# A LoRA and quantized-update linear kernel: the first stage with a permuted contraction, a new order, direct copies of G, and small splits made by GpSimd

## The chip, the core and the metric

One core of one Trainium2 chip runs the program. The metric is the device time of one execution in microseconds (us). TensorE multiplies matrices, VectorE and ScalarE do elementwise work, GpSimd (POOL in the profile) does elementwise work in SBUF and issues DMAs, SyncE issues DMAs. The engines run side by side and wait for each other by semaphores; each takes its own instructions in program order.

## The reference

```python
def _L0_cond_ref(x, A, B, adapter_ids):          # rank 16, SCALING 1
    B_req = B[adapter_ids]; A_req = A[adapter_ids]
    Bx = jnp.einsum('bni,bri->bnr', x, B_req)
    return jnp.einsum('bnr,bor->bno', Bx, A_req)
def _L1_cond_ref(x, weight, bias, scale, wq, wscale, wzp, bq, bscale, bzp):
    dW = jnp.einsum('i,ijk->jk', scale * wscale, wq) + jnp.dot(scale, wzp)
    db = jnp.einsum('i,ij->j', scale * bscale, bq) + jnp.dot(scale, bzp)
    return jnp.einsum('bsi,oi->bso', x, weight + dW) + bias + db
x = x + _L0_cond_ref(x, L0_cond_A, L0_cond_B, itok_B_4_50)
x = x + _L1_cond_ref(x, ...)
```

x is 8 batches of 512 x 2048 f32; wq is 8 adapters of 2048 x 2048 int32 (134 MB, the bulk of what is read); weight is 2048 x 2048; each batch picks one of 64 pairs A (2048 x 16), B (16 x 2048).

## The kernel before

With V = weight + dW + I the output is x V^T + (x B^T) (V A)^T + bias. The kernel makes V in rows of 128 outputs, G = V A for all 8 batches at once (8 x 16 = 128 columns), and per block of 128 tokens t = x B^T. t, G and the bias go through three-way bf16 splits into stacks of 99 rows (6 x 16 + 3), `t_t` and `g_st`, whose product is added to each output tile as one more matmul, the stack product. x, V, A and B go in two f16 parts; a tile takes 3 x 16 matmuls and the stack product.

The work has stages. The **first stage** makes V's first eight rows (outputs 0 to 1023, into `vt0`) and the output of the first two batches for them: 8 blocks x 4 steps of 256 columns = 32 tiles (L1280, stack product L1289). Then come a second stage (outputs 0 to 1023 for the next batches, while V's other eight rows are made, tiles of 512 columns, L1296), and later ones. All transposes of x, V and B go through one helper, `group` (L1195): four 128x128 pieces of the scaled f32 data into a PSUM bank, then ScalarE writes the high f16 part and VectorE the low one (L877 for x and V, `x_lo`, `v_lo`).

A row of V: SyncE loads the weight row (1 MB) and 16 pieces of wq (8 adapters x 2 halves, 0.5 MB each) into four slots; VectorE adds each piece, scaled, to the row (L897, "terms") and so frees the slot; then `v_abs` (ScalarE's sums of magnitudes), `v_scale` (VectorE: power-of-two scale, diagonal `diag`, three parts of the bias, L911 to L920), `v_scaled` (ScalarE), `v_turn` (16 transposes), `v_spread` and `v_rows` (inverse scales and bias row), and after each second row `g` (48 matmuls, L1213), `g_parts` (VectorE) and the store of G's parts to DRAM (`store_g`), from where GpSimd loads them into `g_st` (L470). A block of x: `x_abs`, `x_scale`, `x_scaled`, `x_turn`, `x_lo`, then `t` (32 matmuls), `t_parts` (VectorE, L929 to L942) and `tt` (turning the split t). A and B are loaded by batch (b_nat, a_nat), scaled and split in row 0: `b_abs`, `b_scale` (L985), `b_turn`, `b_lo`; `a_abs`, `a_sum` (16 matmuls against a column of ones, L1248), `a_scale`, `a_scaled` (L1004), `a_lo`.

The order of all of this in the first stage is one table, `first_steps`: each step has a place counted in pieces of wq from the start (16 to a row), the table is sorted, and TensorE, VectorE and ScalarE each walk it and issue their share of each step. It sets each engine's own order and no times. GpSimd follows an order written out by hand, SyncE as well: weight row 0, four pieces of wq, then ids, B and A, then the stream.

## Time and profile before

| | us |
|---|---|
| median of 3 runs (1668.96 to 1670.96) | 1670.09 |
| the profiled execution | 1662.83 |
| its span in the profile | 1661.3 |
| TensorE busy (matmul) | 1494.4 |
| VectorE busy | 1000.2 |
| ScalarE, GpSimd busy | 529.2, 329.9 |

The span is the time from the first to the last record. Busy time counts records on an engine; a matmul's end is modelled, so a busy TensorE is not one at its peak. PEld is the weight load, which runs beside the matmuls. In a timeline row, the bracket tells how long the engine had been idle and for whom; names are those of the program's buffers, without numbers (`half` is the half of V's store that the first stage uses as scratch; `tr` the PSUM banks of transposes; `acc` those of tiles).

### The profile page before, as it was taken

What the parts mean: (1) busy time and instruction counts of PE and PEld (TensorE: products, weight loads), DVE (VectorE), ACT (ScalarE), POOL (GpSimd) and SP (SyncE); (2) the same over time, 40 slices, a digit from 0 to 9 for tenths busy, and PEclk for the clock granted to TensorE, in tenths of its full rate; (3) what the DMA queues carried; (4) which work ended last, traced back from release to release, by engine and by line L of the source; (5) the groups of instructions that cost most, each with busy time, mean ns of one, the idle gap of its engine ahead of it and who ended that gap; (6) DMA issues with size and microseconds to landing.
All of it is one profiled execution on the core that took longest, in us unless ns stands there. A gap on an engine that the chain in (4) does not pass through costs nothing.

```text
span 1661.3 us, 23989 instructions
## 1 busy us (share of the span) xinstructions
PE 1494.4 (90%) x8946; PEld 835.4 (50%) x8946; DVE 1000.2 (60%) x1650; ACT 529.2 (32%) x824; POOL 329.9 (20%) x394
## 2 busy tenths in 40 slices
PE   0436889899999999999999999989999999999996
PEld 0425777787555545555455554434444444444442
DVE  2888887712677666776421223999656656666650
ACT  1545522322443444444422331222222222222220
POOL 0000111222112111121101212762212121222211
PEclk9857998999999999999999999999999999999998
DMA  9888888863888778887523333212222222222210
GB/s 213 299 304 301 282 314 313 274 250 116 301 313 282 266 256 306 312 286 274 190 103 122 111 122 114 98 64 69 98 95 83 80 92 78 83 91 101 97 64 26
DMA packets 108344, 300.83 MB, mean 181 GB/s; under 512 B 34795, under 2 KB 40637, under 8 KB 97122
## 3 DMA queue, kind: packets, MB, share of 16 engines
q1 hardware_dynamic: 77042, 190.10, 33.9%
q10 hardware_dynamic: 18032, 71.70, 11.5%
q0 software_dynamic: 13184, 37.86, 6.2%
q8 instruction: 56, 0.92, 0.2%
q14 instruction: 30, 0.25, 0.0%
HBM read 226.44 MB, written 73.18 MB: 180 GB/s over the span
## 4 chain that ended last, share of the span: by engine, by line
PE 54%; DMA 15%; DVE 15%; issue 7%; ACT 3%; DVEq 2%; ACTq 1%; SPq 1%; POOL 0%; POOLq 0%
PE tr L1369 18%; DMA wq_sb<-in_wq 14%; PE acc L1369 13%; PE acc L1296 12%; PE acc L1280 5%; DVE v_nat L897 4%; PE tr L1195 2%; PE g_ps L1213 2%; ACT xf L600 2%; DVEq L866 1%; DVE half L897 1%; DVE xf L1086 1%; PE tr L1375 1%; DVE xf L1084 1%; DVE vt L1098 1%
## 5 line engine op out<-in xcount | busy, mean ns | idle before, releaser
L1296 PE MATMUL acc<-vt,xt 128*128 128x512 f16 x2304 | 523.2, 379 | 0.0
L1296 PEld LDWEIGHTS acc<-vt,xt 128*128 128x128 f16 x2304 | 222.7, 98 | 234.6
L897 DVE SCALAR_TENSOR_TENSOR v_nat<-wq_sb,coef,v_nat 128x1024 f32<-128x1024 int32 x192 | 244.7, 1302 | 58.9 <-DMA wq_sb<-in_wq 57.3
L477 POOL TENSOR_TENSOR out_sb<-out_sb,v_inv 128x512 f32<-128x512 f32 (+1 forms) x88 | 93.9, 1067 | 608.8 <-ACT out_sb L665 608.6
L1369 PE MATMUL tr<-vt,wq_sb 128*128 128x512 f16 x672 | 151.5, 382 | 7.9 <-POOL vt L538 7.9
L564 POOL TENSOR_TENSOR xt<-xt,v_inv 128x512 f32<-128x512 f32 x56 | 70.7, 1263 | 398.4 <-ACT xt L817 397.8
L1369 PE MATMUL acc<-half,wq_sb 128*128 128x512 f16 x672 | 149.6, 379 | 0.0
L877 DVE TENSOR_TENSOR xt<-tr,xt 128x512 f16<-128x512 f32 x104 | 68.7, 687 | 113.7 <-ACT xt L607 113.7
L1280 PE MATMUL acc<-vt,half 128*128 128x256 f16 x1152 | 135.1, 280 | 0.5 <-ACT out_sb L665 0.5
L1280 PEld LDWEIGHTS acc<-vt,half 128*128 128x128 f16 x1152 | 115.2, 100 | 17.0 <-ACT out_sb L665 1.0
L665 ACT ACTIVATE out_sb<-acc,x_sc 128x512 f32<-128x512 f32 (+1 forms) x80 | 48.0, 600 | 222.0 <-PE acc L1301 130.6
L1369 PEld LDWEIGHTS tr<-vt,wq_sb 128*128 128x128 f16 x672 | 66.0, 98 | 89.1 <-issue 10.9
L1369 PEld LDWEIGHTS acc<-half,wq_sb 128*128 128x128 f16 x672 | 65.7, 98 | 79.4
L897 DVE SCALAR_TENSOR_TENSOR half<-wq_sb,coef,half 128x1024 f32<-128x1024 int32 x64 | 81.7, 1319 | 13.7 <-DMA wq_sb<-in_wq 13.6
L644 ACT ACTIVATE x_nat<-x_nat,x_sc 128x2048 f32<-128x2048 f32 x29 | 58.1, 2005 | 95.9 <-DVE x_sc L873 95.9
L607 ACT ACTIVATE xt<-tr 128x512 f16<-128x512 f32 x104 | 59.0, 597 | 88.2 <-PE tr L1195 88.2
L1296 PE MATMUL acc<-half,xt 128*128 128x512 f16 x384 | 84.2, 379 | 0.0
L1144 DVE TENSOR_TENSOR xf<-xf 128x512 f32<-128x512 f32 x56 | 84.0, 1538 | 0.0
L1369 PE MATMUL tr<-half,v_nat 128*128 128x512 f16 x336 | 74.8, 379 | 0.0
L1369 PE MATMUL acc<-vt,x_nat 128*128 128x512 f16 x336 | 74.8, 379 | 0.0
L1369 PE MATMUL tr<-vt,x_nat 128*128 128x512 f16 x336 | 74.8, 379 | 0.0
L1195 PE MATMUL tr<-ident,x_nat 128*128 128x128 f32 x464 | 70.4, 283 | 4.1 <-ACT x_nat L644 4.1
(177 smaller groups left out, 1788.7 us busy)
## 6 DMA issues: line engine op xcount, KB each, us to landing
wq_sb<-in_wq SPq DMA_DIRECT2D x256, 512.0 KB, 6.3
x_nat<-in_x ACTq DMA_DIRECT2D x29, 1024.0 KB, 7.4
xt_parts<-xt ACTq DMA_DIRECT2D x26, 1024.0 KB
wq_sb<-xt_parts SPq DMA_DIRECT2D x42, 512.0 KB, 4.0
out<-out_sb POOLq DMA_DIRECT2D x56, 256.0 KB, 2.9
out<-xt POOLq DMA_DIRECT2D x56, 256.0 KB, 2.8
v_nat<-in_weight SPq DMA_DIRECT2D x12, 1024.0 KB, 5.0
v_nat<-xt_parts SPq DMA_DIRECT2D x14, 512.0 KB, 4.1
```

The lines of the kernel that those rows point to most:

```text
L477: pool.tensor_tensor(own, own, v_inv[:, cols], ALU.mult).then_inc(out_ready, 1)
L564: pool.tensor_tensor(own, own, v_inv[:, cols], ALU.mult).then_inc(pair_mult, 1)
L607: act.activation(dst, group_view(tr[bank]), ACT.Copy).then_inc(hi_done, 1)
L644: act.activation(place, place, ACT.Copy, scale=x_sc[:, scale_slot, 0:1]).then_inc(x_scaled, 1)
L665: act.activation(out_sb[:, parity, 0:size], acc[parity][:, 0:size], ACT.Copy, scale=inv).then_inc(acc_free, 1)
L877: dve.tensor_tensor(dst, group_view(tr[bank]), part_hi, ALU.subtract).then_inc(tr_free, 1)
L897: dve.scalar_tensor_tensor(dst, wq_sb[:, n % WQ_SLOTS, :], coef[:, 0, a:a + 1], dst, ALU.mult, ALU.add).then_inc(wq_used, 1)
L1144: dve.tensor_tensor(f_tile(2 + j), f_tile(2 + j), f_tile(j), ALU.subtract).then_inc(prep_step, 1)
L1195: last = pe.transpose(tr[bank][:, i * P:(i + 1) * P], src[:, k * P:(k + 1) * P], ident[:])
L1280: pe.matmul(bank, xt_first[q][:, px, k, :], vt0[:, pv, k, step * GP:(step + 1) * GP], start=(k == 0 and s == 0), stop=False)
L1296: pe.matmul(bank[:], xt[:, slot, px, k, :], vt[half][:, pv, k, col:col + TILE], start=(k == 0 and s == 0), stop=False)
L1369: last = pe.matmul(bank[:], x_part[:, px, k, :], v_part(pv, k), start=(start and k == 0 and s == 0), stop=False, skip_group_check=True)
```

## The change

Four things, all in the first stage's code, but one of them with effect beyond it:

- **Contraction permuted.** A is loaded with each partition's 16 outputs as one contiguous run, (p k) instead of (k p). So that all operands agree, `group` transposes every sixteenth column: x, V and B, in every stage. a_nat gets another layout (by_batch).
- **Loads and start.** The ids, B and A are loaded by GpSimd, not SyncE, all B ahead of all A. VectorE starts the terms as soon as two of the scale vectors are there; the bias work comes between later steps.
- **The table.** X blocks every 6 steps instead of 8, tiles every 3 instead of 4 (and not before 14 pieces after their V row pair), A's steps in row 0, many small shifts.
- **GpSimd** walks the table too. It makes t's split (after one ScalarE copy of PSUM, `t_copy`) and the diagonal and bias parts of V (`v_parts`), and puts G's parts into `g_st` by 12 direct SBUF copies and 2 loads of bias rows per step; the store to DRAM moves from ScalarE to GpSimd behind them.

```diff
-    a_v = lora_a.rearrange("n (k p) r -> n p k r", p=P)
+    a_v = lora_a.rearrange("n (p k) r -> n p (k r)", p=P)
...
-        X_FIRST_AT, X_EVERY = 9, 8
+        X_FIRST_AT, X_EVERY = 9, 6
         X_LAST_AT = 152
-        TILE_FIRST_AT, TILE_EVERY = 49, 4
-        B_STEPS = ((2, "b_abs"), (3.5, "b_scale"), (4, "b_turn"), (8, "b_lo"), (8.5, "b_out"))
-        A_STEPS = ((9.5, "a_abs"), (10, "a_sum"), (12.5, "a_scale"), (13, "a_spread"), (14.5, "a_scaled"),
-                   (16.5, "a_hi"), (20.5, "a_lo"), (22, "a_out"))
-        X_STEPS = ((0, "x_abs"), (2, "x_scale"), (2.5, "x_scaled"), (4.1, "x_turn"), (7.5, "x_lo"))
-        T_STEPS = ((7.8, "t"), (9.6, "t_parts"), (10.6, "tt"))
-        V_STEPS = ((0.5, "v_abs"), (3, "v_scale"), (3.1, "v_scaled"), (4.2, "v_turn"), (7.5, "v_lo"),
-                   (8, "v_spread"), (8.2, "v_rows"))
-        G_STEPS = ((8.9, "g"), (14, "g_parts"), (15, "g_store"))
-        TILE_STEPS = ((0, "tile"), (5, "evacuate"))
+        TILE_FIRST_AT, TILE_EVERY, TILE_AFTER_STEP = 48.5, 3, 14
+        BIAS_STEPS = ((1.5, "offsets"), (5.5, "bias_column"))
+        B_STEPS = ((2, "b_abs"), (3.5, "b_scale"), (4, "b_turn"), (8.5, "b_lo"), (9, "b_out"), (11.5, "b_load"))
+        A_STEPS = ((3, "a_abs"), (3.5, "a_sum"), (6, "a_scale"), (6.5, "a_spread"), (8, "a_scaled"), (10, "a_hi"), (14, "a_lo"), (15.5, "a_out"))
+        X_STEPS = ((0, "x_abs"), (1.8, "x_scale"), (2.25, "x_scaled"), (3.69, "x_turn"), (6.75, "x_lo"))
+        T_STEPS = ((7.05, "t"), (9.57, "t_copy"), (9.77, "t_parts"), (11.67, "tt"))
+        V_STEPS = ((0.5, "v_abs"), (3.5, "v_scale"), (3.6, "v_scaled"), (3.7, "v_parts"), (4.2, "v_turn"), (6.5, "v_lo"), (5.5, "v_spread"), (5.7, "v_rows"))
+        G_STEPS = ((8.9, "g"), (11, "g_parts"), (12.5, "stacks"))
+        TILE_STEPS = ((0, "tile"), (2.8, "evacuate"))
...
         for step in range(STEPS):
             place(2 * (step + 1) * PIECES, G_STEPS, step)
+        at = TILE_FIRST_AT
         for n in range(STEPS * FIRST):
-            place(TILE_FIRST_AT + TILE_EVERY * n, TILE_STEPS, n)
+            if n % FIRST == 0:
+                at = max(at, 2 * (n // FIRST + 1) * PIECES + TILE_AFTER_STEP)
+            place(at, TILE_STEPS, n)
+            at += TILE_EVERY
...
-            sp.dma_start(ids_sb[:], ids.rearrange("(a b) -> a b", a=1)).then_inc(ids_in, 16)
-            sp.wait_ge(ids_in, 16)
-            for b in range(BATCHES):
-                n = sp.value_load(ids_sb[0:1, b:b + 1], min_val=0, max_val=lora_a.shape[0] - 1)
-                sp.dma_start(b_nat[b * RANK:(b + 1) * RANK, :],
-                             lora_b[bass.ds(n, 1)].rearrange("n r i -> (n r) i")).then_inc(b_in, 16)
-                sp.dma_start(a_nat[:, :, b * RANK:(b + 1) * RANK],
-                             a_v[bass.ds(n, 1)].rearrange("n p k r -> (n p) k r")).then_inc(a_in, 16)
...
+            pool.wait_ge(ids_in, 16)
+            adapters = [pool.value_load(ids_sb[0:1, b:b + 1], min_val=0, max_val=lora_a.shape[0] - 1)
+                        for b in range(BATCHES)]
+            for b, n in enumerate(adapters):
+                pool.dma_start(b_nat[b * RANK:(b + 1) * RANK, :],
+                               lora_b[bass.ds(n, 1)].rearrange("n r i -> (n r) i")).then_inc(b_in, 16)
+            for b, n in enumerate(adapters):
+                pool.dma_start(a_raw[:, b, :],
+                               a_v[bass.ds(n, 1)].rearrange("n p e -> (n p) e")).then_inc(a_in, 16)
...
                 cols = slice(step * GP, (step + 1) * GP)
-                pool.wait_ge(g_out, 16 * G_STORES * (step + 1))
                 pool.wait_ge(gb_out, 16 * 2 * (step + 1))
                 for b in range(FB):
                     to = slice(b * HALF + step * GP, b * HALF + (step + 1) * GP)
-                    pool.dma_start(g_st[0:6 * RANK, to], g_dram[b, :, cols]).then_inc(gs_first, 16)
-                    pool.dma_start(g_st[6 * RANK:STACK, to], gb_dram[:, cols]).then_inc(gs_first, 16)
+                    pool.dma_start(g_st[6 * RANK:STACK, to], gb_dram[:, cols]).then_inc(gs_first[b], 16)
+                pool.wait_ge(g_ok, step + 1)
+                for b in range(FB):
+                    to = slice(b * HALF + step * GP, b * HALF + (step + 1) * GP)
+                    for row, part in enumerate(G_ROWS):
+                        pool.dma_start(g_st[row * RANK:(row + 1) * RANK, to],
+                                       g_p[b * RANK:(b + 1) * RANK, part, :]).then_inc(gs_first[b], 16)
+                store_g(pool, step, cols, [g_p[:, n] for n in range(3)], g_first_out)
...
+            def t_parts(q):
+                thrice = t_f[:].rearrange("p (u r) -> p u r", u=1).to_broadcast([P, 3, RANK])
+                twice = t_rest[:].rearrange("p (u r) -> p u r", u=1).to_broadcast([P, 2, RANK])
+                pool.wait_ge(t_copied, q + 1)
+                if q:
+                    pool.wait_ge(tt_done, q)
+                pool.tensor_tensor(t_f[:], t_both[:, RANK:], t_both[:, 0:RANK], ALU.add).then_inc(t_steps, 1)
+                pool.wait_ge(x_scale, q + 1)
+                pool.tensor_copy(t_st[:, 6 * RANK:STACK], x_sc[:, q, 0:1].to_broadcast([P, 3]))
+                pool.wait_ge(t_steps, T_POOL * q + 1)
+                pool.tensor_copy(t_st[:, 0:3 * RANK].rearrange("p (u r) -> p u r", u=3), thrice).then_inc(t_steps, 1)
+                pool.wait_ge(t_steps, T_POOL * q + 2)
+                pool.tensor_tensor(t_rest[:], t_f[:], t_st[:, 0:RANK], ALU.subtract).then_inc(t_steps, 1)
+                pool.wait_ge(t_steps, T_POOL * q + 3)
+                pool.tensor_copy(t_st[:, 3 * RANK:5 * RANK].rearrange("p (u r) -> p u r", u=2), twice).then_inc(t_steps, 1)
+                pool.wait_ge(t_steps, T_POOL * q + 4)
+                pool.tensor_tensor(t_st[:, 5 * RANK:6 * RANK], t_rest[:], t_st[:, 3 * RANK:4 * RANK],
+                                   ALU.subtract).then_inc(t_split, 1)
+
+            def v_parts(r):
+                pool.wait_ge(v_scale, r + 1)
+                if r:
+                    pool.wait_ge(v_bc, r)
+                pool.tensor_tensor(diag[:], ident[:], v_sc[:, 1:2].to_broadcast([P, P]), ALU.mult)
+                pool.tensor_tensor(b_tmp[:], b_col[:, r:r + 1], v_sc[:, 0:1], ALU.mult).then_inc(v_steps, 1)
+                pool.wait_ge(v_steps, V_POOL * r + 1)
+                pool.tensor_copy(b_parts[:, 0:1], b_tmp[:]).then_inc(v_steps, 1)
+                pool.wait_ge(v_steps, V_POOL * r + 2)
+                pool.tensor_tensor(b_rest[:], b_tmp[:], b_parts[:, 0:1], ALU.subtract).then_inc(v_steps, 1)
+                pool.wait_ge(v_steps, V_POOL * r + 3)
+                pool.tensor_copy(b_parts[:, 1:2], b_rest[:]).then_inc(v_steps, 1)
+                pool.wait_ge(v_steps, V_POOL * r + 4)
+                pool.tensor_tensor(b_parts[:, 2:3], b_rest[:], b_parts[:, 1:2], ALU.subtract).then_inc(v_diag, 1)
+
+            for kind, i in first_steps:
+                if kind == "t_parts":
+                    t_parts(i)
+                elif kind == "v_parts":
+                    v_parts(i)
+                elif kind == "b_load":
+                    pool.wait_ge(bt_out, 16)
+                    load_bt(0)
+                elif kind == "x_lo" and i == PER_BATCH:
+                    pool.wait_ge(t_done, PER_BATCH)
+                    load_bt(1)
+                elif kind == "keep" and i == 0:
                     pool.wait_ge(t_done, 2 * PER_BATCH)
                     load_bt(2)
-                if q == FIRST - 2 and step < STEPS - 1:
-                    load_first_stacks(step + 1)
-                cols = slice(step * GP, (step + 1) * GP)
-                store_tile(out_v[q, :, cols], n, n % 2, cols)
+                elif kind == "stacks":
+                    load_first_stacks(i)
+                elif kind == "evacuate":
+                    step, q = first_tile(i)
+                    cols = slice(step * GP, (step + 1) * GP)
+                    store_tile(out_v[q, :, cols], i, i % 2, cols)
...
+                elif kind == "t_copy":
+                    if i:
+                        act.wait_ge(t_steps, T_POOL * (i - 1) + 1)
+                    act.wait_ge(t_done, i + 1)
+                    act.activation(t_both[:], t_ps, ACT.Copy).then_inc(t_copied, 1)
...
-                elif kind == "t_parts":
-                    t_parts(i, i)
                 elif kind == "g_parts":
                     if i:
-                        dve.wait_ge(g_out, 16 * G_STORES * i)
+                        dve.wait_ge(g_first_out, 16 * G_STORES * i)
+                        for b in range(FB):
+                            dve.wait_ge(gs_first[b], 16 * (G_STORES + 1) * i)
                     g_parts(i, g_ps[:, 0:GP], g_f, g_rest, [g_p[:, n] for n in range(3)])
...
+                by_tile = src[:].rearrange("p (c k) -> p k c", k=KB)
                 for i in range(GROUP):
-                    k = m * GROUP + i
-                    last = pe.transpose(tr[bank][:, i * P:(i + 1) * P], src[:, k * P:(k + 1) * P], ident[:])
+                    last = pe.transpose(tr[bank][:, i * P:(i + 1) * P], by_tile[:, m * GROUP + i, :], ident[:])
...
-                        if block_q == 0:
-                            pe.wait_ge(gs_first, 16 * 2 * FB * (step + 1))
+                        if block_q % PER_BATCH == 0:
+                            pe.wait_ge(gs_first[block_q // PER_BATCH], 16 * (G_STORES + 1) * (step + 1))
```

The first place is VectorE in row 0 of V: L897 (L963 after) are the terms, two to four pieces to a row here; L985 (L1060) begins b_scale; L997 (L1072) begins a_scale; L991 (L1066) is b_lo. Before, four pieces of wq lie between the setup and b_scale:

```order
L977 SCALAR_TENSOR_TENSOR b_col<-g_ps,coef,b_col 128x16 x8
L897 SCALAR_TENSOR_TENSOR v_nat<-wq_sb,coef,v_nat 128x1024 x4
L985 TENSOR_TENSOR tot<-sums 128x1
...
L897 SCALAR_TENSOR_TENSOR v_nat<-wq_sb,coef,v_nat 128x1024 x4
L991 TENSOR_TENSOR half<-tr,half 128x4x8x16 x4
L897 SCALAR_TENSOR_TENSOR v_nat<-wq_sb,coef,v_nat 128x1024 x4
...
L897 SCALAR_TENSOR_TENSOR v_nat<-wq_sb,coef,v_nat 128x1024 x2
L997 COPY sums<-misc 128x1
```

After, setup, terms and A's scale alternate:

```order
L963 SCALAR_TENSOR_TENSOR v_nat<-wq_sb,coef,v_nat 128x1024 x2
...
L963 SCALAR_TENSOR_TENSOR v_nat<-wq_sb,coef,v_nat 128x1024 x2
L1060 TENSOR_TENSOR tot<-sums 128x1
...
L963 SCALAR_TENSOR_TENSOR v_nat<-wq_sb,coef,v_nat 128x1024 x2
L1046 TENSOR_SCALAR b_col<-g_ps,c 128x16
L1049 SCALAR_TENSOR_TENSOR b_col<-g_ps,coef,b_col 128x16 x8
L1072 COPY sums<-misc 128x1
...
L1075 TENSOR_SCALAR diag<-ident,a_sc 128x128
L963 SCALAR_TENSOR_TENSOR v_nat<-wq_sb,coef,v_nat 128x1024 x2
L1079 TENSOR_TENSOR half<-half,g_ps 128x16x8x16
L963 SCALAR_TENSOR_TENSOR v_nat<-wq_sb,coef,v_nat 128x1024 x2
L1066 TENSOR_TENSOR half<-tr,half 128x4x8x16 x4
```

The start of a_scale moved from behind the fourteenth piece of row 0 to behind the sixth, and a_scaled (L1004, L1079) from behind row 0 to behind its eighth.

The second place is TensorE around row 7's transposes (L1195 before, L1273 after; 16 transposes). L1280 (L1358) is a tile's 48 matmuls, L1289 (L1367) its stack product, L1213 (L1291) is g. Before:

```order
L1195 MATMUL tr<-ident,half 128x128 x16
L1280 MATMUL acc<-vt,half 128x256 x48
L1289 MATMUL acc<-g_st,t_t 128x256
L1202 MATMUL g_ps<-diag,ones 128x128
L1203 MATMUL g_ps<-ident_b,b_three 3x128
L1213 MATMUL g_ps<-vt,half 128x256 x48
L1280 MATMUL acc<-vt,half 128x256 x48
L1289 MATMUL acc<-g_st,t_t 128x256
L1280 MATMUL acc<-vt,half 128x256 x48
L1289 MATMUL acc<-g_st,t_t 128x256
L1280 MATMUL acc<-vt,xt 128x256 x96
L1289 MATMUL acc<-g_st,t_t 128x256 x2
```

After:

```order
L1358 MATMUL acc<-vt,half 128x256 x48
L1367 MATMUL acc<-g_st,t_t 128x256
L1358 MATMUL acc<-vt,half 128x256 x48
L1367 MATMUL acc<-g_st,t_t 128x256
L1273 MATMUL tr<-ident,half 128x128 x16
L1280 MATMUL g_ps<-diag,ones 128x128
L1281 MATMUL g_ps<-ident_b,b_three 3x128
L1291 MATMUL g_ps<-vt,half 128x256 x48
L1358 MATMUL acc<-vt,xt 128x256 x96
L1367 MATMUL acc<-g_st,t_t 128x256 x2
L1358 MATMUL acc<-vt,half 128x256 x48
L1367 MATMUL acc<-g_st,t_t 128x256
```

Three tiles moved from behind row 7's transposes to ahead of them, one of them from between transposes and g.

The third place is GpSimd at the end of a step. Before, the loads of step 0's stacks and what follows:

```order
L470 DMA g_st<-g_stack 96x256
L471 DMA g_st<-bias_stack 3x256
L470 DMA g_st<-g_stack 96x256
L471 DMA g_st<-bias_stack 3x256
L477 TENSOR_TENSOR out_sb<-out_sb,v_inv 128x256
L479 DMA out<-out_sb 128x256
```

After, the same place (L362 is the store of G to DRAM, L502 begins a t split, L519 the V parts):

```order
L479 DMA g_st<-bias_stack 3x256 x2
L484 DMA g_st<-xf 16x256 x12
L362 DMA g_stack<-xf 8x16x256 x6
L502 TENSOR_TENSOR t_f<-t_both 128x16
...
L492 TENSOR_TENSOR out_sb<-out_sb,v_inv 128x256
L494 DMA out<-out_sb 128x256
L519 TENSOR_TENSOR diag<-ident,v_sc 128x128
L520 TENSOR_TENSOR b_tmp<-b_col,v_sc 128x1
```

Loads of 96 rows became 12 copies of 16 rows, six stores joined the queue, and splits and scalings of tiles alternate behind them.

## Rows read from the trace of the kernel before

**Rows 1.** The page's slices, 40 equal parts of the span, busy tenths
```profile
PE   0436889899999999999999999989999999999996
...
DMA  9888888863888778887523333212222222222210
```

**Rows 2.** Stretches: from:to, length, busy us of each engine (instructions), granted clock, DMA
```profile
40.00:65.70 25.70, 12.99 (x59) 12.51 (x60) 19.25 (x29) 11.10 (x12) 0.70 (x1) 1.00 0.91 331
65.70:328.60 262.90, 187.38 (x1656) 161.79 (x1655) 216.37 (x380) 107.68 (x171) 33.07 (x52) 0.82 0.83 297
82.00:90.00 8.00, 3.68 (x18) 3.31 (x17) 8.00 (x9) 3.19 (x7) 0.00 (x0) 0.50 0.82 270
328.60:404.40 75.80, 72.62 (x660) 64.51 (x658) 9.68 (x31) 18.80 (x32) 17.06 (x28) 1.00 0.50 186
404.40:819.20 414.80, 401.64 (x2506) 214.52 (x2504) 278.34 (x536) 185.47 (x280) 68.33 (x84) 1.00 0.80 282
```

**Rows 3.** VectorE's groups, 0 to 337 us: busy us, mean ns, idle before
```profile
L897 DVE SCALAR_TENSOR_TENSOR half<-wq_sb,coef,half 128x1024 f32<-128x1024 int32 x64 | 81.7, 1319 | 13.7 <-DMA wq_sb<-in_wq 13.6
L897 DVE SCALAR_TENSOR_TENSOR v_nat<-wq_sb,coef,v_nat 128x1024 f32<-128x1024 int32 x64 | 81.0, 1296 | 20.0 <-DMA wq_sb<-in_wq 19.7
...
L1004 DVE TENSOR_TENSOR half<-half,g_ps 128x2048 f32<-128x2048 f32 x1 | 2.3, 2280 | 0.0
```

**Rows 4.** The timeline's start: SyncE, ScalarE, VectorE (start us, length us)
```profile
15.80 0.41 SPq L388 DMA_DIRECT2D half<-in_lora_a  x1
17.00 2.65 SPq L386 DMA_DIRECT2D half<-in_lora_b  x1
...
36.68 1.06 ACT L600 ACTIVATE xf<-half 128x1024 bf16<-128x1024 f32 x1 [29.41 <-DMA half<-in_lora_b]
...
39.08 0.16 DVE L985 TENSOR_TENSOR tot<-sums 128x1 f32<-128x1 f32 x1 [17.02 <-ACT xf L600]
```

**Rows 5.** SyncE's waits, 0 to 420 us: total, times, longest
```profile
SPq L385 <- DMA ids_sb<-in_ids: 9.3, 1, 9.3
```

**Rows 6.** DMA issues, 0 to 337 us: KB each, median us to landing
```profile
half<-in_lora_b SPq DMA_DIRECT2D x8, 128.0 KB, 4.4
...
small<-in_scale ACTq DMA_DIRECT2D x1, 4.0 KB, 5.5
```

**Rows 7.** GpSimd's groups, 65.7 to 328.6 us
```profile
L477 POOL TENSOR_TENSOR out_sb<-out_sb,v_inv 128x256 f32<-128x256 f32 x19 | 14.6, 768 | 68.2 <-ACT out_sb L665 68.0
```

**Rows 8.** TensorE's timeline: a_sum, and one block of 16 transposes
```profile
53.00 6.99 PE L1248 MATMUL misc<-ones,half 128*128 128x1 f32 x32 [7.07 <-ACT half L699]
...
88.31 3.64 PE L1195 MATMUL tr<-ident,half 128*128 128x128 f32 x16 [4.32 <-DVE vt L877]
```

**Rows 9.** VectorE's timeline: V parts of row 7, then one t split
```profile
332.53 0.28 DVE L911 TENSOR_SCALAR diag<-ident,v_sc 128x128 f32<-128x128 f32 x1
...
333.70 0.16 DVE L920 TENSOR_TENSOR b_three<-b_rest,b_three 128x1 bf16<-128x1 f32 x1
...
405.44 0.17 DVE L929 COPY t_lo<-misc 128x16 f32<-128x16 f32 x1 [25.70 <-PE misc L1224]
...
406.81 0.17 DVE L942 TENSOR_TENSOR t_st<-t_rest,t_st 128x16 bf16<-128x16 f32 x1
```

**Rows 10.** The timeline of the tail: VectorE, TensorE, GpSimd
```profile
328.32 0.29 DVE L902 TENSOR_TENSOR half<-half,ident 128x128 f32<-128x128 f32 x1
...
334.80 1.97 PE L1195 MATMUL tr<-ident,half 128*128 128x128 f32 x16 [2.13 <-ACT half L616]
...
359.56 0.53 POOL L470 DMA_DIRECT2D g_st<-g_stack  x1 [13.29 <-DMA g_stack<-xf]
...
398.98 0.27 PE L1289 MATMUL acc<-g_st,t_t 99*128 99x256 bf16 x1
...
404.34 0.27 PE L1289 MATMUL acc<-g_st,t_t 99*128 99x256 bf16 x1
```

**Rows 11.** The stretch after the first stage, transposes (L1195) alone
```profile
404.40:1020.00 615.60, 75.03 (x496) 61.16 (x496) 1.00 0.63 225
```

101 lines of the change are left out of this document (57 added, 44 removed).

## The prediction, made before the changed kernel ran

> **What bounds the kernel now.** I first read the page's slices. TensorE's digits are 0 to 8 in the first nine slices and 9 almost without a break from there on, while the DMA digits are 8 and 9 in those same first slices [rows 1]. So there are two kernels in one. A table by stretch shows it [rows 2]: from 404.4 us TensorE is busy 401.64 of 414.80 us at full granted clock; what the change does from there on can only count if it touches TensorE's own instructions. Before 404.4 us nothing is full: from 65.7 to 328.6 us VectorE is busy 216 of 263 us, TensorE 187, the DMA engines 0.83 of the time at 297 GB/s. Here the kernel streams eight rows of V, 16 pieces of wq each (0.5 MB), through four slots, and VectorE frees a slot with each term. Its idle time before the terms is 33.7 us, all but 0.4 of it on wq [rows 3]. Neither a faster VectorE nor a faster DMA alone would give its whole saving: VectorE's other work keeps slots from being refilled, and the stream's latency keeps VectorE waiting.
>
> The first stage thus has three parts: a start (0 to about 66 us), a stream (to 328.6), and a tail (to 404.4) in which no wq arrives, the DMA moves 186 GB/s and TensorE has 72.6 us of work in 75.8 [rows 2].
>
> **The start.** SyncE gets to the first A only at 15.80, then goes pair by pair. ScalarE waits 29.41 us for B, until 36.68, and VectorE 17.02 us for ScalarE, until 39.08 [rows 4]. After the change the ids go first on GpSimd's queue. No row shows that load there. Below, the small scale load, took 5.5 us; above, SyncE waited 9.3 us for the ids behind wq [rows 5, 6]. I take the low end, since nothing of size stands ahead: ids at 6. The eight register loads come all at once: SyncE had 0.79 us between an A issue and the next B issue (16.21 to 17.00), so 6.4 us. GpSimd's issue of a stack load takes 0.53, SyncE's of a B up to 2.65 [rows 4, 10]; at 0.8 the eight B take 6.5 us, and 4.4 us to land [rows 6]: B is there at 6 + 6.4 + 6.5 + 4.4 = 23 us, 25 with contention, instead of 36.7. So the first stall, b_scale, ends at about 27 and not 39. But the new order puts the A chain ahead of the fourth pair of terms: A is issued behind B (6 us more, landed at 31), a_abs takes some 2, a_sum 7.0 (32 records, [rows 8]), so VectorE passes a_scale at about 40, after three pairs of terms instead of two, and with a_scaled and a_lo (2.3 us each, [rows 3]) inside row 0 where before they came behind it. From there row 0 needs 5 pairs at 2.6 (two of 1.3, [rows 3]), these two, b_lo 2.5 and x_scale 1.2: 21 us, so 61 to 64 with the stream's waits. Before, row 0 ended at 65.7 with 4.6 us of A work still to do: the same work stood done at 70.3. Gain **8 us**, bounds 3 (a_scale later by 5 us) and 14 (ids and issues at the low ends). A in pieces of 1 KB instead of 64 bytes frees DMA time in the same stretch; that lies inside the bound.
>
> **The stream.** VectorE loses two kinds of work. The t split takes it 1.54 us each time (405.44 to 406.98) and goes to ScalarE (one copy) and GpSimd: 8 x 1.54 = 12.3 us. The diagonal and the bias parts take 332.53 to 333.86, 1.33 us: seven of them lie ahead of the last V sum, 9.3 us [rows 9]. Together 21.6 us of 216. What of it comes back as time no row shows. Below nothing: if the stream is the bound, the same bytes at 297 GB/s take the same time, 0. Above: all of it, which needs 297 x 263/241 = 324 GB/s; the stretch 40 to 65.7 shows 331 [rows 2], so the engines can. VectorE idles 33.7 us on wq against 216 busy, so the stretch is nearer to VectorE than to the stream; I take 60%, **13 us**. X blocks every 6 pieces instead of 8 move work from rows 4 to 7 into rows 1 to 3 and add none. GpSimd is busy 33 of 263 us [rows 2]; the t split and the V parts, six small instructions each, hide there. GpSimd's own arithmetic rows are 0.77 us for 128x256 [rows 7]; at that length for each, a split is 4.6 us, and its turn on TensorE has about 2 pieces (over 4 us) after it: ScalarE's copy of t^T and a tile's stack product would wait behind it if that cover were gone, not VectorE.
>
> **The tail.** Before, the last V sum is at 328.32, row 7's transposes at 334.80, and behind them TensorE has 11 tiles (21 to 31), g3 and one x turn until 404.34: 76.0 us [rows 10]. The new table has tiles 21 to 23 ahead of row 7's turn, so 8 tiles are left. From the last sum: 6.5 us to the transposes (v_abs, v_scale, v_scaled, unchanged), 2.0 for them, 1.8 until VectorE's last v_lo is out, g3 5.3 (48 products like a tile's), eight tiles at 5.36 (398.98 to 404.34), the x turn 2.0: 60.5 us. That is 15.5 less. It asks that tiles 16 to 23 are done in time: 8 x 5.36 + 2.4 = 45 us in the 22 pieces from g2 to row 7's turn, which at 2.05 us a piece are 45 us. It just fits.
> G's stack: before, it went to DRAM first, and GpSimd issued its loads at 359.56, after 13.29 us of waiting, some 9 us after VectorE's parts. Now GpSimd issues six direct copies for the first batch (6 x 0.53 = 3.2 us); landing as B's, 4.4 us, they are ready 7.6 us after the parts, and the parts 2.6 us after g3, while TensorE needs them 10.7 us after g3 (two tiles). Just in time or just late; I charge 2 us. Then GpSimd still issues 6 copies and 6 stores (6.4 us), which delays only the scaling of tile 24. Tail gain **13.5 us**, bounds 5 (TensorE two tiles behind) and 15.5.
>
> **The edit with no row: strided transposes.** A loaded as (p k) permutes the contraction, so every transpose of x, V and B now reads columns 16 elements (64 bytes) apart instead of adjacent ones. The data is the 128x128 operand that is loaded as weights. And the load is what bounds such fp32 pairs: a_sum, with a single moving column, still takes 6.99/32 = 0.22 us a record [rows 8]. This edit is not confined to the first stage: 496 transposes lie between 404.4 and 1020 us [rows 11], 31 blocks of 16, where TensorE has no slack, plus two blocks in the tail. Below, its price is 0; a gain is excluded, since no instruction goes away. For the top, the nearest row is the same block at half pace: 3.64 us at a granted clock of 0.50 (1.2 GHz) against 1.97 at 1.00 (2.4 GHz) [rows 2, 8, 10]; if a strided read halved the load's rate, a block would cost 1.67 more: 33 x 1.67 = 55 us. I take 0: the rows show the load following the engine's own clock, so memory is not what limits it at either level, and at the lower one it has a reserve of nearly two. That is weak, hence the weight of the first rival.
> The Trainium skill speaks against this edit (Advanced Engine Details and Errata, SBUF Cachelines): a line has 16 bytes, two hits on a line are needed to hide its latency, and there is a penalty when each access goes to another line, as here with 64 bytes between elements. By that rule the sum moves towards the 55 us end; no row of the kernel before shows such a read.
>
> **Sum.** 8 + 13 + 13.5 = 34.5 us. The profiled execution took 1662.8 (span 1661.3, 1.5 around it) and becomes 1628.3. The three timed runs have their median at 1670.1, 7.3 above the profiled one; I add that: **1635.5 us**, 2.1% faster. All upper bounds (14 + 21.6 + 15.5) give 1619, all lower ones (3 + 0 + 5) 1662.
>
> **Rivals.**
> 1. The strided load is slow, at full price: 1635.5 + 55 = 1691 us, slower. For it: TensorE has no slack after 404 us. Against: the pace follows the engine's clock. It decides from 34.5/33 = 1.05 us a block, 65 ns a transpose. Chance 0.13. Half the price gives 1663, faster by little: 0.05.
> 2. The stream is the bound and takes its part of the gain back as new waits on wq. Only the tail and half the start count, 13.5 + 4: 1652.5. For it: the DMA share is 0.83 here and 0.80 in the next stage, where wq streams through the same slots [rows 2]. Against: 331 GB/s before 65.7. Chance 0.17.
> 3. GpSimd's queue becomes the chain: 20 issues of 0.53 us (10.6 us) stand ahead of t splits, V parts or tile scalings at each of four steps, so that g's stack or a turn of t is late. 10 us back: 1645.5. For it: GpSimd takes its work strictly in the table's order. Against: 33 us busy of 263. Chance 0.08.
> The forecast has 0.57.
> The Trainium skill (GPSIMD Engine Reference, Engine selection) prefers VectorE for elementwise work, GpSimd being about 2x slower on two inputs. By that rule the moved 21.6 us are 43 of GpSimd's 230 idle ones; it weighs only in rival 3.
>
> **Chances and range.** Runs of this kernel differ by 0.1%, so 0.2% is about what can be told from no change. Forecast, rivals 2 and 3 and most of the half-price case are faster: 0.84; within 0.2%: 0.03; slower, rival 1: 0.13. A range that leaves out rival 1 and the far low end is 1618 to 1662.
>
> **What would show it.** Right: the last V sum near 307 us instead of 328, the second stage's first 512-column tile near 368 instead of 404, 16 transposes at full clock still 1.97 us, VectorE's idle time on wq some 9 us above 33.7; B's first sum at about 25 us and a stall at a_scale until about 40. Wrong: blocks of transposes of 3 us and more; tiles 21 to 23 still behind row 7's turn; VectorE waiting on wq by 20 us more; TensorE waiting for g_st at each step.

## The result, and the profile after

The changed kernel takes 1657.4 us (median of 12 runs, 1652.2 to 1666.0) beside 1669.7 for the kernel before on the same chip; the recorded ratio of the two is 0.9936, with a 95% interval from 0.9917 to 0.9954. That is 0.64% or 10.7 us faster (the two medians lie 12.3 us apart), where I forecast 34.5 us. Its profiled execution took 1654.5 us, with a span of 1653.0 (before: 1661.3).

The stretches come first, as in [rows 2]: from and to, length, busy us of each engine, granted clock, DMA share, GB/s. Row 0's sum is at 67.48 (before 65.74), the last V sum at 325.17 (328.32), the second stage's first tile of 512 columns at 390.92 (405.26).

```profile
67.48:325.17 257.69, 190.37 (x1747) 168.19 (x1748) 199.54 (x278) 107.15 (x178) 110.12 (x194) 0.90 0.86 302
107.07:152.06 44.99, 22.16 (x218) 19.45 (x217) 34.35 (x56) 25.27 (x42) 17.96 (x41) 0.69 0.75 272
325.17:390.92 65.75, 62.36 (x591) 55.61 (x590) 9.35 (x25) 17.68 (x30) 24.71 (x48) 1.00 0.58 214
390.92:808.54 417.62, 402.70 (x2474) 219.31 (x2471) 278.15 (x536) 184.38 (x277) 70.51 (x84) 1.00 0.79 280
```

The stretch of the V rows went from 262.6 to 257.7 us, but 4.6 us of A's work left it for the start, so it gained 0.3. VectorE is busy 199.5 us in it instead of 216.4. Of these 16.8 us, 4.6 are A's; the rest is the moved work, whose 21.6 us had been read with the short gaps between its instructions. So the work did go away. VectorE's groups in that stretch (busy, mean ns of one, idle time ahead) say where the time went.

```profile
L963 DVE SCALAR_TENSOR_TENSOR half<-wq_sb,coef,half 128x1024 f32<-128x1024 int32 x64 | 83.2, 1332 | 23.8 <-DMA wq_sb<-in_wq 23.4
L963 DVE SCALAR_TENSOR_TENSOR v_nat<-wq_sb,coef,v_nat 128x1024 f32<-128x1024 int32 x48 | 61.2, 1307 | 14.0 <-DMA wq_sb<-in_wq 13.8
...
L943 DVE TENSOR_TENSOR half<-tr,half 128x512 f16<-128x512 f32 x24 | 14.9, 680 | 3.9 <-ACT half L666 3.9
...
L1016 DVE TENSOR_SCALAR xf<-g_ps,a_sc,b_sc 128x256 f32<-128x256 f32 x3 | 1.6, 542 | 5.5 <-PE g_ps L1291 5.1 <-DMA g_st<-bias_stack 0.4
...
L947 DVE TENSOR_TENSOR tot<-sums 128x1 f32<-128x1 f32 x7 | 1.1, 154 | 3.8 <-ACT xf L659 3.6
```

The same stretch of the kernel before:

```profile
L897 DVE SCALAR_TENSOR_TENSOR half<-wq_sb,coef,half 128x1024 f32<-128x1024 int32 x64 | 81.7, 1319 | 13.7 <-DMA wq_sb<-in_wq 13.6
L897 DVE SCALAR_TENSOR_TENSOR v_nat<-wq_sb,coef,v_nat 128x1024 f32<-128x1024 int32 x48 | 61.0, 1301 | 14.1 <-DMA wq_sb<-in_wq 14.0
```

The wait on wq in this stretch is 37.2 us, and was 27.6 (the 33.3 on wq in [rows 3] include 5.7 outside it). A wait for TensorE of 5.1 us is new; the waits for ScalarE are 8.0 us in all, where they were 6.6.

At the start, ScalarE's first sum of B, VectorE's first scale, its wait for A's sum, and row 0's end stand as in [rows 4], and the landing times as in [rows 6]:

```profile
31.71 1.06 ACT L659 ACTIVATE xf<-half 128x1024 bf16<-128x1024 f32 x1 [24.93 <-DMA half<-in_lora_b]
...
34.11 0.16 DVE L1060 TENSOR_TENSOR tot<-sums 128x1 f32<-128x1 f32 x1 [17.02 <-ACT xf L659]
...
45.08 0.16 DVE L1072 COPY sums<-misc 128x1 f32<-128x1 f32 x1 [4.84 <-PE misc L1326]
...
67.48 0.29 DVE L968 TENSOR_TENSOR v_nat<-v_nat,ident 128x128 f32<-128x128 f32 x1
```
```profile
half<-in_lora_b POOLq DMA_DIRECT2D x8, 128.0 KB, 11.5
half<-in_lora_a POOLq DMA_DIRECT2D x8, 128.0 KB, 13.9
...
ids_sb<-in_ids POOLq DMA_DIRECT2D x1, 0.0 KB, 6.6
```

B is there at 31.7 and not at 36.7, yet VectorE stalls the same 17.02 us, because it now reaches B's scale 5 us earlier. The ids, issued at 1.55, landed in 6.6 us, at 8.1 and not 6; the 128 KB loads took 11.5 us, not 4.4. They did not move alone. SyncE had issued four more pieces of wq at 10.80 to 17.44 (first line), which landed from 22.8 to 34.9 us, beside B (22.0 to 31.7). From 16 to 31 us SyncE's queue, q1, and GpSimd's, q0, moved nearly the same bytes (packets, MB, share of the 16 engines):

```profile
10.80 6.64 SPq L382 DMA_DIRECT2D wq_sb<-in_wq  x4
...
q1 hardware_dynamic: 347, 1.27, 40.8%
q0 software_dynamic: 300, 1.19, 40.1%
```

In row 2 of V the timeline of GpSimd, TensorE and VectorE shows one more thing: the load of B's parts for the second batch goes out at 126.75, behind V's bias parts and a t split, and TensorE and VectorE wait for what follows from it.

```profile
118.37 1.37 POOL L519 TENSOR_TENSOR diag<-ident,v_sc 128x128 f32<-128x128 f32 x1 [10.02 <-DVE v_sc L975]
...
123.33 0.19 POOL L526 CAST b_three<-b_rest 128x1 bf16<-128x1 f32 x1
...
126.75 0.61 POOL L471 DMA_DIRECT2D bt<-b_parts  x1
...
134.48 0.21 PE L1301 MATMUL misc<-bt,half 128*128 128x32 f16 x1 [7.13 <-DMA bt<-b_parts]
...
142.56 0.54 DVE L1016 TENSOR_SCALAR xf<-g_ps,a_sc,b_sc 128x256 f32<-128x256 f32 x1 [5.09 <-PE g_ps L1291]
```

The tail, beside [rows 10]: row 7's transposes, g3, the first stack product, and the last tile of 256 columns.

```profile
334.17 1.97 PE L1273 MATMUL tr<-ident,half 128*128 128x128 f32 x16
338.03 5.40 PE L1291 MATMUL g_ps<-vt,half 128*128 128x256 f16 x48 [1.52 <-ACT b_row L687]
...
355.32 0.39 PE L1367 MATMUL acc<-g_st,t_t 99*128 99x256 bf16 x2 [1.42 <-DMA g_st<-xf]
...
390.00 0.27 PE L1367 MATMUL acc<-g_st,t_t 99*128 99x256 bf16 x1
```

From the last V sum to the start of the last stack product it took 64.8 us (76.0 before), a gain of 11.2. So the first stage ends 14.3 us earlier. Behind it 6.0 us are lost again: the second stage takes 4.8 us longer, the rest 1.2. That leaves the 8.3 us between the two profiled executions.

### The profile page after: what moved, and what is told of

It reads as the page before. It is cut to its first block, busy times and chain, and to the rows that moved or that the text cites. A ratio compares the mean times of both kernels' runs of the same rounds, so it can differ in the third digit from the quotient of the medians.

```text
span 1653.0 us, 23987 instructions
## 1 busy us (share of the span) xinstructions
PE 1491.7 (90%) x8946; PEld 841.1 (51%) x8946; DVE 988.4 (60%) x1546; ACT 530.0 (32%) x832; POOL 425.8 (26%) x571
## 4 chain that ended last, share of the span: by engine, by line
PE 57%; DMA 14%; DVE 13%; issue 6%; ACT 4%; DVEq 2%; POOL 1%; ACTq 1%; POOLq 0%; SPq 0%
PE tr L1447 18%; PE acc L1374 14%; PE acc L1447 13%; DMA wq_sb<-in_wq 11%; PE acc L1358 4%; DVE v_nat L963 3%; PE tr L1273 3%; PE g_ps L1291 2%; ACT xf L659 2%; DVEq L932 1%; DMA x_nat<-in_x 1%; DVE xf L1164 1%; DVE half L963 1%; DMA half<-in_lora_a 1%; PE tr L1453 1%
## 5 line engine op out<-in xcount | busy, mean ns | idle before, releaser
L963 DVE SCALAR_TENSOR_TENSOR v_nat<-wq_sb,coef,v_nat 128x1024 f32<-128x1024 int32 x192 | 243.9, 1298 | 55.9 <-DMA wq_sb<-in_wq 53.5
L492 POOL TENSOR_TENSOR out_sb<-out_sb,v_inv 128x512 f32<-128x512 f32 (+1 forms) x88 | 100.9, 1146 | 583.3 <-ACT out_sb L724 583.2
L943 DVE TENSOR_TENSOR xt<-tr,xt 128x512 f16<-128x512 f32 x104 | 68.6, 686 | 119.1 <-ACT xt L666 118.9
L1358 PE MATMUL acc<-vt,half 128*128 128x256 f16 x1152 | 129.3, 273 | 1.4 <-ACT out_sb L724 1.4
L1358 PEld LDWEIGHTS acc<-vt,half 128*128 128x128 f16 x1152 | 112.0, 98 | 15.6 <-ACT out_sb L724 2.2
L1447 PEld LDWEIGHTS acc<-half,wq_sb 128*128 128x128 f16 x672 | 65.7, 98 | 79.4
L963 DVE SCALAR_TENSOR_TENSOR half<-wq_sb,coef,half 128x1024 f32<-128x1024 int32 x64 | 83.2, 1332 | 23.8 <-DMA wq_sb<-in_wq 23.4
L1273 PE MATMUL tr<-ident,x_nat 128*128 128x128 f32 x464 | 71.8, 287 | 18.5 <-ACT x_nat L703 18.5
L1273 PEld LDWEIGHTS tr<-ident,x_nat 128*128 128x128 f32 x464 | 69.7, 193 | 32.5 <-ACT x_nat L703 18.8
L659 ACT ACTIVATE xf<-x_nat 128x1024 bf16<-128x1024 f32 x58 | 61.3, 1057 | 44.7 <-DMA x_nat<-in_x 33.0
```

Of the source, the lines that this page charges most:

```text
L492: pool.tensor_tensor(own, own, v_inv[:, cols], ALU.mult).then_inc(out_ready, 1)
L659: s = act.activation(junk, src[:, h * PIECE:(h + 1) * PIECE], ACT.Abs, bias=c0[:] if done is v_abs else 0.0, accum_out=sums[:, col + h:col ...
L943: dve.tensor_tensor(dst, group_view(tr[bank]), part_hi, ALU.subtract).then_inc(tr_free, 1)
L963: dve.scalar_tensor_tensor(dst, wq_sb[:, n % WQ_SLOTS, :], coef[:, 0, a:a + 1], dst, ALU.mult, ALU.add).then_inc(wq_used, 1)
L1273: last = pe.transpose(tr[bank][:, i * P:(i + 1) * P], by_tile[:, m * GROUP + i, :], ident[:])
L1358: pe.matmul(bank, xt_first[q][:, px, k, :], vt0[:, pv, k, step * GP:(step + 1) * GP], start=(k == 0 and s == 0), stop=False)
```

## The experiments

All are edits of the changed kernel, but for e15, an edit of the kernel before. The times in us are those of one profiled execution each: row 0's sum, the last V sum, the second stage's first tile, and from there to the last spread of a V row's scale on TensorE. The ratios are to the kernel before on the same chip. The second stage varies from profile to profile (412 to 423 us, TensorE's clock 0.99 or 1.00), so under 3 us nothing is read from it but where a group of rows shows it. The stretch is the time from row 0's sum to the last V sum (257.7 us in the changed kernel), the tail from there to the second stage's first tile (65.8; 76.9 before).

| kernel | row 0 | last sum | first tile | second stage | ratio, 95% interval |
|---|---|---|---|---|---|
| before | 65.7 | 328.3 | 405.3 | 412.8 | 1 |
| changed | 67.5 | 325.2 | 390.9 | 417.6 | 0.9936, 0.9917 to 0.9954 |
| e1 plain contraction | 78.2 | 335.1 | 401.1 | 416.7 | 1.0021, 0.9999 to 1.0043 |
| e2 small work on VectorE | 66.5 | 327.9 | 393.6 | 417.7 | 0.9960, 0.9943 to 0.9978 |
| e3 x every 8 | 68.6 | 331.5 | 397.8 | 415.6 | 0.9961, 0.9940 to 0.9982 |
| e4 half of wq | 67.5 | 304.4 | 375.9 | 417.8 | 0.9844, 0.9809 to 0.9879 |
| e5 B's parts early | 68.4 | 325.1 | 391.8 | 418.1 | 0.9918, 0.9888 to 0.9947 |
| e6 e5 and block 7 late | 66.8 | 322.4 | 388.7 | 416.5 | 0.9916, 0.9890 to 0.9942 |
| e7 B and A steps late | 62.9 | 319.0 | 386.2 | 421.0 | 0.9915, 0.9885 to 0.9945 |
| e8 G through DRAM | 68.2 | 334.7 | 409.8 | 416.9 | 1.0052, 1.0033 to 1.0070 |
| e9 old order | 67.6 | 332.3 | 411.3 | 420.6 | 1.0054, 1.0029 to 1.0079 |
| e10 e9, small on VectorE | 68.2 | 337.2 | 414.3 | 416.8 | 1.0028, 1.0001 to 1.0055 |
| e11 old tiles | 67.5 | 326.9 | 406.8 | 422.8 | 1.0027, 1.0004 to 1.0050 |
| e12 e6 and e7 | 62.6 | 315.5 | 387.0 | 420.0 | 0.9877, 0.9839 to 0.9914 |
| e13 e12, small on VectorE | 62.5 | 318.9 | 384.8 | 415.9 | 0.9861, 0.9837 to 0.9885 |
| e14 A, B by SyncE | 59.7 | 317.6 | 385.0 | 421.7 | 0.9905, 0.9881 to 0.9929 |
| e15 permuted alone | 60.1 | 323.9 | 401.6 | 412.2 | 0.9968, 0.9952 to 0.9983 |
| e16 e6, e14, small on VectorE | 60.2 | 318.9 | 384.5 | 418.3 | 0.9903, 0.9884 to 0.9922 |
| e17 e16 and e7 | 63.4 | 322.3 | 388.3 | 416.3 | 0.9920, 0.9903 to 0.9937 |

My theory after the result was that two terms had failed: B's landing at the start, and the value of VectorE's relief in the stream. For the second there were rivals: the stream takes it, the table's new order takes it, or GpSimd's queue does.

**e1, the contraction as before.**
```diff
-    a_v = lora_a.rearrange("n (p k) r -> n p (k r)", p=P)
+    a_v = lora_a.rearrange("n (k p) r -> n p k r", p=P)
...
-                    last = pe.transpose(tr[bank][:, i * P:(i + 1) * P], by_tile[:, m * GROUP + i, :], ident[:])
+                    last = pe.transpose(tr[bank][:, i * P:(i + 1) * P], src[:, k * P:(k + 1) * P], ident[:])
```


> The changed kernel with the contraction as it was before: A loaded in 64-byte pieces (now by GpSimd), all transposes of x, V and B from adjacent columns. Theory A, strided transposes are free: the second stage stays at about 419.5 us (it was 414.8 before the change) and only the start moves, A landing later by 2 to 5 us; the whole is 0 to 5 us slower than the changed kernel (1657.4), so 1657 to 1662. Theory B, the strided reads cost the 4.7 us that the second stage lost and some of the first stage's gain: second stage back at 415, whole 1650 to 1655.

Row 0's sum came 10.7 us later, twice what theory A gave, and the second stage was 0.9 us shorter. The whole is 14 us slower than the changed kernel by the ratios (1.0021 and 0.9936), which neither theory had. TensorE's groups in the second stage, of the changed kernel, then of this one:

```profile
L1374 PE MATMUL acc<-vt,xt 128*128 128x512 f16 x1536 | 352.2, 380 | 0.0
L1273 PE MATMUL tr<-ident,x_nat 128*128 128x128 f32 x256 | 39.2, 276 | 0.0
L1273 PE MATMUL tr<-ident,v_nat 128*128 128x128 f32 x128 | 20.8, 286 | 10.7 <-DVE xt L943 10.7
...
L1273 PEld LDWEIGHTS tr<-ident,x_nat 128*128 128x128 f32 x256 | 38.2, 190 | 9.5 <-issue 0.6
```
```profile
L1373 PE MATMUL acc<-vt,xt 128*128 128x512 f16 x1536 | 351.0, 379 | 0.0
L1272 PE MATMUL tr<-ident,x_nat 128*128 128x128 f32 x256 | 38.6, 273 | 0.0
L1272 PE MATMUL tr<-ident,v_nat 128*128 128x128 f32 x128 | 19.6, 276 | 11.6 <-DVE xt L942 11.6
...
L1272 PEld LDWEIGHTS tr<-ident,x_nat 128*128 128x128 f32 x256 | 31.7, 141 | 12.3 <-issue 0.7
```

The weight load of a strided tile is recorded at 190 ns and not 141, but the transposes of x take 39.2 instead of 38.6 us and those of V 20.8 instead of 19.6: 1.8 us for 384 transposes, 5 ns each. The products around them differ by 1.2 us too, but not by the stride: in e15, whose transposes are strided as well, they take

```profile
L1300 PE MATMUL acc<-vt,xt 128*128 128x512 f16 x1536 | 350.9, 379 | 0.0
```

So the strided transposes cost under 2 us here, and theory A holds for them nearly. What was not seen is that A in 64-byte pieces, issued by GpSimd, would have made the start 12.5 us later than before. GpSimd's last issue of A shows how:

```profile
41.50 1.16 POOL L464 DMA_DIRECT2D half<-in_lora_a  x1 [14.73 <-issue]
```

It came 14.73 us after the seventh, and this load landed at 46.8 us, where the last of the changed kernel's landed at 36.1. What held the issue back, the trace does not show.

**e2, t's split and V's bias parts back on VectorE.**
```diff
-                    v_parts(i)
...
-                    v_to_pow2(i)
+                    v_pow2(i)
...
+                elif kind == "t_parts":
+                    t_parts(i, i)
```


> The changed kernel with t's split and V's diagonal and bias parts back on VectorE (21.6 us of its time in the stream). My forecast's view (stretch nearer to VectorE): the stretch from row 0's sum to the last V sum grows from 257.7 to about 270 us, whole 1670. Rival, the stream's latency and the table's order bound the stretch: VectorE's waits for wq (37.8 us in the stretch) and for TensorE and ScalarE (about 15) shrink instead, the stretch grows by 0 to 5 us, whole 1657 to 1663.

The stretch grew by 3.7 us (257.7 to 261.4) and the whole by 0.0024 of 1670, 4 us, with intervals that overlap. The rival holds for the stretch. Its waits for wq:

```profile
DVE half L956 <- DMA wq_sb<-in_wq: 18.5, 18, 3.5
DVE v_nat L956 <- DMA wq_sb<-in_wq: 9.9, 6, 3.9
```

They are 28.4 us here and 37.2 in the changed kernel, and VectorE's wait of 5.1 us for TensorE is gone.

**e3, x blocks every 8 pieces.**
```diff
-        X_FIRST_AT, X_EVERY = 9, 6
+        X_FIRST_AT, X_EVERY = 9, 8
...
-        TILE_FIRST_AT, TILE_EVERY, TILE_AFTER_STEP = 48.5, 3, 14
+        TILE_FIRST_AT, TILE_EVERY, TILE_AFTER_STEP = 56, 3, 14
```


> The changed kernel with x blocks every 8 pieces instead of 6, at the same offsets; the first eight tiles begin 7.5 pieces later so that block 7 is there. Theory order: the denser x blocks make the new waits of VectorE in rows 1 to 3 (x_scale on ScalarE 3.6, x_lo 3.7, g_parts on TensorE 5.1 us); they fall to under 4 together and the stretch to the last V sum shrinks by 6 to 10 us, whole about 1649. Theory stream: the same stretch of 257 to 259 us, the waits come back as waits for wq, whole 1655 to 1660.

Neither: rows 1 to 3 took 117.4 us instead of 128.0, rows 4 to 7 145.5 instead of 129.7, and the stretch grew by 5.2. The denser x blocks are worth having. The theory that they ate the gain fell.

**e4, half of wq's bytes in rows 1 to 7.**
```diff
+                    size = PIECE // 2 if isinstance(r, int) and r else PIECE
-                    sp.dma_start(wq_sb[:, n % WQ_SLOTS, :], ...
+                    sp.dma_start(wq_sb[:, n % WQ_SLOTS, 0:size], ...
```


> The changed kernel with only the first 512 of 1024 columns of each wq piece loaded in rows 1 to 7 of the first stage (rows 1 to 7 of V are then computed from partly old data): 28 MB less. It measures what the stream's bandwidth costs in all. If transfers bound the stretch: VectorE's wait for wq falls from 37.8 to under 5 us and the stretch from 257.7 to 215 to 225. If order (the waits for ScalarE and TensorE, and slots freed late) bounds it: it falls by less than 15 us.

The stretch fell by 20.8 us, to 236.9, between the two:

```profile
67.52:304.41 236.89, 183.40 (x1693) 163.21 (x1694) 198.70 (x279) 106.19 (x177) 108.81 (x192) 0.87 0.62 205
```

With the DMA engines busy 0.62 of the time VectorE still idles 38 us: 8.4 on wq, 7.6 on TensorE, 15 on ScalarE, the rest in gaps between its own instructions. Rows 2 and 3 of V still take 42.9 and 41.1 us. So half of the bytes cost 21 us of this stretch, and about 23 hang on the waits for TensorE and ScalarE. The kernel leaves out part of V; its time is no rival to the others.

**e5, the load of B's parts moved ahead in GpSimd's queue.**
```diff
-                elif kind == "x_lo" and i == PER_BATCH:
+                elif kind == "t" and i == PER_BATCH - 1:
                     pool.wait_ge(t_done, PER_BATCH)
                     load_bt(1)
```


> The changed kernel with one issue moved in GpSimd's queue: the load of B's parts for the second batch goes out as soon as block 3's product is done (step 34) and not behind V's bias parts and t's split of block 3 (step 39.75). Theory queue (GpSimd's new work delays this load, so TensorE waits 7.1 us for it at block 4's product, g0 ends late and VectorE waits 5.1 us for it): these two waits go, row 2 of V falls from 45.0 to about 39 us, whole 3 to 6 us faster than the changed kernel's 1657.4 (ratio to before 0.990 to 0.992). Theory stream: the waits come back as waits for wq, ratio still 0.9936.

Row 2 of V took 39.4 us as expected, and TensorE's 7.1 and VectorE's 5.1 us of waiting are gone. But row 1 took 42.3 us (39.6) and row 6 33.5 (32.0), the stretch is only 1.1 us shorter, and the ratio lies within the interval of the changed kernel. VectorE's wait for wq grew from 37.2 to 40.9 us: most of what was gained came back there. GpSimd's queue did delay that load (rival 3's mechanism), for little.

**e6, block 7 of x three pieces later as well.**
```diff
-            place(X_FIRST_AT + X_EVERY * q, ...
+            place(X_FIRST_AT + X_EVERY * q + (3 if q == FIRST - 1 else 0), ...
```


> The kernel with the early load of B's parts, and block 7 of x three pieces later in the table (54 instead of 51): its buffer is that of block 6, so at a distance of 6 pieces ScalarE waited 6.0 us for its load and VectorE 3.6 us for its scale and 3.7 for its high parts. Theory order: these waits go too, row 3 of V falls from 43.4 to about 38 us, ratio to before 0.987 to 0.990. Theory stream: same as without this edit, waits for wq grow by as much.

Row 3 of V stayed at 43.3 us: the wait for ScalarE moved (2.8 and 4.4 us) and did not go. Stretch 255.6. The theory of order was wrong in this place.

**e7, the first steps of B and A later.**
```diff
-        B_STEPS = ((2, "b_abs"), (3.5, "b_scale"), (4, "b_turn"), ...
-        A_STEPS = ((3, "a_abs"), (3.5, "a_sum"), (6, "a_scale"), ...
+        B_STEPS = ((2, "b_abs"), (5.5, "b_scale"), (5.6, "b_turn"), ...
+        A_STEPS = ((5.7, "a_abs"), (5.8, "a_sum"), (9.5, "a_scale"), ...
```


> The changed kernel with the first steps of B two pieces later and those of A three later in the table, so that VectorE does three pairs of terms before it waits for B's scale, and two more before A's. Theory order: in the changed kernel VectorE stands 17.0 us at B's scale and 4.8 at A's with loaded pieces of wq in the slots; row 0's sum, now at 67.5, comes at 60 to 63, whole 4 to 7 us faster than the changed kernel. Theory transfers: the start is bound by its 17 MB at 252 GB/s, row 0's sum stays at 66 to 68.

Row 0's sum came 4.6 us earlier, at 62.9, but half of that is `a_lo` (2.3 us), which now runs behind it. The first stage ended 4.7 us earlier. VectorE's fifth and sixth terms:

```profile
22.20 1.28 DVE L963 SCALAR_TENSOR_TENSOR v_nat<-wq_sb,coef,v_nat 128x1024 f32<-128x1024 int32 x1 [5.08 <-DMA wq_sb<-in_wq]
28.40 1.29 DVE L963 SCALAR_TENSOR_TENSOR v_nat<-wq_sb,coef,v_nat 128x1024 f32<-128x1024 int32 x1 [4.92 <-DMA wq_sb<-in_wq]
```

The order theory holds in part: VectorE had stood at B's scale while pieces landed that it could have added. But 10 us of its waits in the start are now for wq. In the whole the ratio, 0.9915 beside 0.9936, shows 3.5 us; the two intervals overlap.

**e8, G's stack through DRAM.**
```diff
-                        pool.dma_start(g_st[row * RANK:(row + 1) * RANK, to],
-                                       g_p[b * RANK:(b + 1) * RANK, part, :]) ...
+                pool.wait_ge(g_first_out, 16 * G_STORES * (step + 1))
+                    pool.dma_start(g_st[0:6 * RANK, to], g_dram[b, :, cols]) ...
```


> The changed kernel with G's stack of the first stage through DRAM as before (GpSimd stores G's parts, waits, and loads two stacks) instead of 12 direct copies. Theory: the direct copies are what keeps TensorE from waiting behind g3; without them the stack of step 3 lands 5 to 8 us later than now, TensorE waits 5 to 8 us for it instead of 1.4, and the tail (65.1 us from the last V sum) grows to 70 to 73. Rival: the tail's gain is the table's alone, 65 to 67 us.

The tail and the first stack product behind g3:

```profile
334.73:409.80 75.07, 67.39 (x623) 59.40 (x621) 8.99 (x25) 18.05 (x31) 20.20 (x38) 0.95 0.51 188
```
```profile
372.59 0.61 PE L1363 MATMUL acc<-g_st,t_t 99*128 99x256 bf16 x2 [5.81 <-DMA g_st<-g_stack]
```

The tail is 9.3 us longer, more than TensorE's wait of 5.8; TensorE is also busy 67.4 us in it instead of 62.4. The stretch is 8.8 us longer, which no theory had: TensorE waits there for the stack of steps 1 and 2 as well (6.5 and 7.5 us), and VectorE waits 8.0 us for ScalarE at the turns of V, where it waited 0.5. Tiles after 3 pieces need the direct copies. Without them the kernel is slower than the kernel before.

**e9 and e10, the old numbers of the table for x, t, V, g and the tiles; then the small work on VectorE too.** Two of the seven lines:
```diff
-        X_FIRST_AT, X_EVERY = 9, 6
+        X_FIRST_AT, X_EVERY = 9, 8
...
-        G_STEPS = ((8.9, "g"), (11, "g_parts"), (12.5, "stacks"))
+        G_STEPS = ((8.9, "g"), (14, "g_parts"), (15, "stacks"))
```


> The changed kernel with the old numbers of the table for x, t, V, g and the tiles (x every 8 pieces, g's parts at 14, a tile every 4, its evacuation at 5); the steps of A and B, the direct copies, the permuted contraction and GpSimd's split and bias parts stay new. Theory order: the new numbers bring the tail (13.5 us forecast, 10.9 measured); without them the tail is 72 to 76 us instead of 65.1 and the stretch before it 250 to 258, whole 1658 to 1668. My forecast's sizes: the stretch 245 (13 us of VectorE's time come back, and the waits of rows 1 to 3 are gone).

> The kernel with the old numbers of the table, and t's split and V's bias parts back on VectorE. Against that kernel it measures what GpSimd's part is worth in the old order. Forecast's view: 13 us of stretch. What the same edit did in the new order: 3.7 us. If the new order is what ate the gain, the pair differs by 10 or more; if the stream takes it in either order, by 2 to 5.

The tail is 78.9 us in e9, longer than the 72 to 76 expected, and the stretch 264.8: with the old numbers the load of B's parts stands behind G's 18 copies and stores in GpSimd's queue, TensorE waits 17.4 us for it, and VectorE waits 22.0 us for ScalarE at the turns. In e10 TensorE waits for that load nearly as long (16.6 us). The pair differs by 4.3 us of stretch, about as in the new order; here VectorE's wait for wq differs by 4.0 only (35.5 and 31.5), and the waits for ScalarE and TensorE together differ by 11.7. In the whole the kernel with the small work on VectorE is not slower (1.0028 and 1.0054, intervals that overlap). The new order did not eat the gain.

**e11, the tiles as before.**
```diff
-        TILE_FIRST_AT, TILE_EVERY, TILE_AFTER_STEP = 48.5, 3, 14
+        TILE_FIRST_AT, TILE_EVERY, TILE_AFTER_STEP = 49, 4, 17
...
-        TILE_STEPS = ((0, "tile"), (2.8, "evacuate"))
+        TILE_STEPS = ((0, "tile"), (5, "evacuate"))
```


> The changed kernel with the tiles alone as before (from 49, one every 4 pieces, evacuation 5 pieces later; eleven of them behind row 7's turn). Theory: the tile table makes nearly all of the tail's gain, tail 76 to 80 us instead of 65.1, and the three tiles that it takes out of the stretch free at most 2 us there; whole 10 to 14 us slower than the changed kernel, 1668 to 1672. Rival: tiles crowd the stream (TensorE late for the turns of x and V), the stretch shrinks by 5 to 8 us and the whole loses 5.

Tail 79.9 us with TensorE busy 78.9 of it, stretch 1.6 us longer, whole 15 us slower. The tile table makes the tail's gain; it costs the stretch nothing.

**e12, e5 to e7 together.** The three diffs above.

> The changed kernel with three edits of the order together: early load of B's parts, block 7 of x three pieces later, and the first steps of B and A two and three pieces later. If the edits add up: row 0's sum at 62 to 63 us, stretch 255.5, tail 66, ratio to before 0.988 to 0.990 (about 1649 us). If the stream takes the earlier start back, ratio 0.9915 as for each alone.

Stretch 252.9 and row 0 at 62.6, and the ratio is 0.9877, a little better than expected. But the first stage ends at 387.0, no earlier than with e7 alone (386.2): the tail grew to 71.4 us, TensorE busy 68.3 of it. TensorE had fallen behind, and ends the stage now.

**e13, e12 with the small work on VectorE.** The edit is that of e2.

> The kernel with the three repaired orders and t's split and V's bias parts back on VectorE; against the combined kernel (stretch 252.9, first stage done at 386.95). If the table's order hid VectorE's relief, it is worth more here than the 3.7 us of the changed kernel: stretch 262 or more. If the stream takes it, 3 to 5 us again: stretch 256 to 258, and TensorE, which now ends the stage, gives part of that back: first stage done at 387 to 390.

VectorE's groups in the stretch, e12, then e13:

```profile
L963 DVE SCALAR_TENSOR_TENSOR half<-wq_sb,coef,half 128x1024 f32<-128x1024 int32 x64 | 82.6, 1317 | 22.2 <-DMA wq_sb<-in_wq 21.9
L963 DVE SCALAR_TENSOR_TENSOR v_nat<-wq_sb,coef,v_nat 128x1024 f32<-128x1024 int32 x48 | 60.5, 1297 | 16.3 <-DMA wq_sb<-in_wq 16.3
```
```profile
L956 DVE SCALAR_TENSOR_TENSOR half<-wq_sb,coef,half 128x1024 f32<-128x1024 int32 x64 | 82.4, 1323 | 17.3 <-DMA wq_sb<-in_wq 17.1
L956 DVE SCALAR_TENSOR_TENSOR v_nat<-wq_sb,coef,v_nat 128x1024 f32<-128x1024 int32 x48 | 60.5, 1301 | 8.8 <-DMA wq_sb<-in_wq 8.8
```

This pair shows the stream's term most plainly. Taking 21.6 us of work from VectorE raises its wait for wq from 25.9 to 38.2 us, by 12.3; another 5 us go into waits for ScalarE; the stretch gains 3.5, and TensorE's backlog gives that back: the first stage ends at 384.8 with the work on VectorE, and at 387.0 without. The kernel of e13 has the best ratio of those that leave nothing out: 1646.5 us, 0.9861, ahead of both kernels; that of e12 lies within its interval.

**e14, A and B loaded by SyncE behind the first four pieces.**
```diff
-                pool.dma_start(b_nat[b * RANK:(b + 1) * RANK, :], ...
+                sp.dma_start(b_nat[b * RANK:(b + 1) * RANK, :], ...
```


> The changed kernel with A's and B's parts loaded by SyncE, after GpSimd's early load of the ids and behind the first four wq pieces, B first. In the changed kernel GpSimd's B loads took 11.5 us from issue to landing (4.4 before, by SyncE) and B's sum began at 31.7. Theory queue (loads issued by GpSimd land late): B lands 4 to 6 us after its issue, B's sum begins at 25 to 28 and row 0's sum comes 3 to 5 us earlier than 67.5. Theory traffic (weight, wq and x load at the same time): B lands 10 to 12 us after its issue here too, row 0's sum at 67 or later, since SyncE issues wq later.

```profile
25.39 1.06 ACT L658 ACTIVATE xf<-half 128x1024 bf16<-128x1024 f32 x1 [18.61 <-DMA half<-in_lora_b]
```
```profile
half<-in_lora_b SPq DMA_DIRECT2D x8, 128.0 KB, 7.7
half<-in_lora_a SPq DMA_DIRECT2D x8, 128.0 KB, 6.2
```

The same loads at nearly the same time (SyncE issued B's at 13.01 to 16.88, GpSimd at 13.49 to 18.01) land in 7.7 us, and A's in 6.2 instead of 13.9. B's sum begins at 25.4, VectorE's stall is 10.8 us, and row 0's sum comes 7.8 us earlier. The 7.7 us lie between the two theories. But the edit changed two things: the queue that issues, and what moves beside it. SyncE issued its next wq pieces only from 22.65 on, behind B and A; in the changed kernel it had issued eight by 17.4, and the last four landed from 22.8 to 34.9, while B's and A's loads did. In every run in which SyncE issued A and B (this one, e15, the kernel before) no piece of wq moved beside most of them. So the 3.8 us that B gained, and A's 7.7, are not shown to be the queue's, and how they divide between queue and traffic stays open. The later pieces of wq cost nothing: in the changed kernel SyncE stood from 17.4 until 36.5 anyway.

**e15, the permuted contraction alone in the kernel before.**
```diff
-    a_v = lora_a.rearrange("n (k p) r -> n p k r", p=P)
+    a_v = lora_a.rearrange("n (p k) r -> n p (k r)", p=P)
...
-                sp.dma_start(a_nat[:, :, b * RANK:(b + 1) * RANK],
+                sp.dma_start(a_raw[:, b, :],
```

> The kernel before with the permuted contraction alone: A in 1 KB pieces by SyncE, every transpose strided. Theory: A's load in 64-byte pieces cost the start 10.7 us when GpSimd issued it (the changed kernel against the one with the plain contraction: row 0's sum at 67.5 and 78.2); here, where A's loads are spread between SyncE's other issues, it gains 2 to 6 us before 70 us, and the strided transposes cost 3 us in the second stage (412.8 to 416), as between the same two kernels: whole -3 to +1 us. Rival, the gain is as large as there: 8 us or more.

Row 0's sum came 5.6 us earlier, the second stage was as before (412.2; transposes of V 20.3 us instead of 19.6), the whole 0.32% faster: 5 us, more than the 3 given and less than the rival's 8. The start gained what was given; the 3 us expected as the price of the strides are what did not show. Half of what the full change brings comes from this edit alone.

**e16 and e17, everything repaired, with SyncE's loads.** e16 has the diffs of e2, e5, e6 and e14; e17 that of e7 too.

> The changed kernel with A and B loaded by SyncE, B's parts for the second batch loaded early, block 7 three pieces later, and t's split and V's bias parts on VectorE. Adding up: row 0's sum at 59.7 (e14), stretch 256.4 (e13), tail 66: first stage done at 382, against 384.8 with the later steps and GpSimd's loads; ratio to before 0.984 to 0.987. If TensorE bounds the stage by now: first stage done at 384 to 387 all the same, ratio 0.987.

> The same with B's first steps two pieces and A's three pieces later in the table. If the stall for B (10.8 us with SyncE's loads) is still VectorE's idle time with loaded slots, row 0's sum comes at 56 to 58 and the whole is 1 to 3 us faster than the kernel without this edit; if both edits remove the same waste, row 0's sum stays at 59 to 60 and the ratio is the same within 0.2%.

In e16 row 0 ends at 60.2, but row 1 takes 47.0 us (42.7 in e13), and the first stage ends at 384.5, where e13's ends at 384.8. Against e17 it shows that the late steps (e7) and SyncE's loads remove the same waste: together they make row 0 later (63.4). The ratio of e16, 0.9903, is short of the 0.984 to 0.987 expected, although its first stage ends where e13's does.

## Why the prediction was right or wrong, by its steps

The sign was right and the mechanism of the tail too. The size was off by a factor of three. The three terms brought 14.3 us of the 34.5, and 6.0 of that were lost behind the first stage. In each term:

- **The stream, 13 us forecast, 0.3 measured: the step that failed.** "The stretch is nearer to VectorE than to the stream; I take 60%." The relief itself, measured by three pairs of kernels, is 3.7, 4.3 and 3.5 us of 21.6, a sixth to a fifth and not 60%. What stood in its place is rival 2 and order together: waits for wq took 8.8 us of it in the changed kernel (e2), 12.3 in the repaired order (e13) and 4.0 in the old one (e10), and waits for TensorE or ScalarE much of the rest. The forecast's sign for that, 9 us more of wait for wq, did show (9.6 in the stretch); I had read it as harmless. The stream moved at 302 GB/s and not at the higher rate that I took to be there (297 before, 324 for the whole relief). The step also set 33.7 us of idle time, read from 0 to 337 us, beside 216 busy in the stretch, where it is 27.8. But VectorE's idle share does not tell what a relief brings: VectorE frees the slots, so each wait for wq is a piece of a loop through VectorE, SyncE's issue and the landing. Of the 3.7, 3.4 us were lost again elsewhere in the stretch; e5 and e6 recover 2.1, and the rest stays open.
- **The start, 8 forecast, 2.8 measured.** The step "4.4 us to land, B is there at 23, 25 with contention" failed: 11.5 us to land and 31.7. The 4.4 us came from loads that had the engines nearly without wq; here four pieces of wq moved beside them, and GpSimd issued them. e14 takes both away and B is there at 25.4; which of the two weighs more stays open. The ids came at 8.1 and not 6; the register loads (5.3 us to B's first issue at 13.49, not 6.4) and the issues (4.5 us, not 6.5) made that up. "A in pieces of 1 KB lies inside the bound" was the other miss: it is 10.7 us with GpSimd's issue and 5.6 alone (e1, e15). Without it the start would have been a loss, so that this term came out as a gain at all was luck.
- **The tail, 13.5 forecast, 11.2 measured.** 16 transposes at 334.17 behind tile 23, eight tiles behind g3, TensorE's wait for the stack 1.4 us (2 charged): as worked out. Tiles 16 to 23 did not quite fit: tile 23 ran until 334.2, so row 7's turn came 9.0 us after the last sum and not 6.5, and that is the difference.
- **Strided transposes, 0 forecast, under 2 us measured in the second stage** (1.8 by e1, 1.3 by e15). Rival 1 fell. A block of 16 still takes 1.97 us. The Trainium skill (Advanced Engine Details and Errata, SBUF Cachelines) expects a penalty where each access hits another 16-byte line; the recorded load shows one, 190 ns instead of 141, but a transpose costs only 5 ns more by its rows. The measurement decides.
- **Behind the first stage, 0 forecast, 6.0 lost.** In the second stage TensorE's busy time rose by 2.8 us, the transposes' 1.8 among them, and 2 us are small new waits, for the stack's bias rows (1.2) and for t's split (2.3 instead of 1.0). How much of this is the variation between profiles stays open.
- **Rival 3** (GpSimd's queue) occurred once, at 126.75, and its repair was worth about a microsecond. The moved work took GpSimd 45.9 us in the stretch, near the 43 given. The old table would have made it matter more (e9).

Of the cases put down beforehand, rival 2 (1652.5 us) is nearest to the measured 1657.4. It had the stream's term right and nothing for what was lost behind the first stage.

## What to carry to other kernels

Where an engine both consumes a stream and frees its slots, its idle time on the stream is no measure of what relieving it will bring; halve the bytes, or move the work and back, and read what the waits do. A load that is moved to another queue and another time is a different load: ask what will move beside it, and take its landing time from loads in the same traffic. And after a stage gets shorter in one place, look which engine has the backlog: here it was TensorE after 5 us.

## What the runs showed of the hardware

- Loads of 128 KB issued by GpSimd landed in 11.5 and 13.9 us with four 0.5 MB pieces of wq in flight beside them; the same loads, issued by SyncE from 0.5 us earlier on and with those pieces behind them, in 7.7 and 6.2.
- Weight loads of 128x128 f32 with columns 64 bytes apart are recorded at 190 ns and not 141, and the transposes with them take 5 ns more each.
- GpSimd's smallest instructions take 1.1 to 1.4 us while VectorE's terms run (118.37 to 123.26), and 0.19 right after (123.33); VectorE's terms on one buffer took 1319 ns before and 1332 after, but 1317 in e12, with the same work on GpSimd, and 1323 in e13, without it. The Trainium skill (GPSIMD Engine Reference, Specifications) has both engines share their way into SBUF, with contention where VectorE reads two inputs from there, as these terms do; the trace agrees for GpSimd, and VectorE's terms show no clear loss.
- TensorE's granted clock was 0.69 in row 2 of V, where it was busy 22.2 of 45.0 us, 0.90 over the whole stretch and 1.00 in the tail, so what TensorE does late in row 2 it also does slowly: g0 took 7.2 us there and g3 5.4.
